# Row maxima over two PSUM banks in one operation, scores and exponentials in halves, in an attention and feed-forward kernel

## The chip, the cores and the metric

The kernel runs on one core of a Trainium2 chip. The metric is device time in microseconds of one execution; the time before is 758.14 us, the median of three runs (757.92 to 760.16). Names of engines in the profile: PE is TensorE's matmul, PEld its weight load, DVE is VectorE, ACT is ScalarE, POOL is GpSimd, SP is SyncE.

## The reference

Four batches of 256 tokens of width 256 pass through two layers, each a cross-attention over a context of 1601 rows and a feed-forward part. The change touches only the second cross-attention, which has 16 heads of width 16:

```python
q = _qdq(x) @ _qdq(wq).T + bq
kv = cond @ wkv.T + bkv                 # cond: 1601 rows per batch
k, v = jnp.split(kv, 2, axis=-1)
attn = jax.nn.softmax(jnp.einsum('bnhd,bmhd->bhnm', q, k) * scale, axis=-1)
o = jnp.einsum('bhnm,bmhd->bnhd', attn, v).reshape(B, N, C)
out = _qdq(o) @ _qdq(wp).T + bp         # _qdq rounds a row to 127 steps of its largest value
```

A softmax needs the maximum of each row of scores, so every score is made twice here: once with queries on the partitions, to take the maximum along the row, and once with keys on the partitions, to take exponentials and weigh the values.

## The kernel before, in words

The first 300 us hold the first layer (attention on 128 keys, then a routed feed-forward part with experts). After that comes the loop that the change is about. It is cut into 16 "quads", four for each batch, each of four heads. A quad has 13 steps, one for each tile of 128 keys (the last has 65). All engines walk the same list of steps, which is fixed when the program is built: `BESIDE` holds for each step the side jobs that are laid into it (keys and values of the next batch, queries, the feed-forward tail of the batch before) and the maxima of the quad after this one.

In step i of a quad, TensorE makes the scores of tile i in `scores` (two calls, two heads each, 256 query columns a head; line L1451), ScalarE takes exponentials of all 1024 columns in one ACTIVATE (L1874), and TensorE weighs the values with the exponentials of tile i - 1 in `weigh` (L1471). The scores lie in PSUM banks 2 and 3 for even i and 4 and 5 for odd i, so the scores of one step can be written while the exponentials of the step before are still read. `sc_mm` counts finished scores and `ex_rdy` finished exponentials.

The maxima are a stream beside this. A quad has 4 heads, 2 tiles of 128 queries and 4 chunks of 400 or 401 keys, so 32 score chunks. `max_scores` makes a chunk (L1362) in bank 0 or 1 in turn, and waits before it until the chunk two before has been reduced. `max_chunk` on VectorE (L2208) reduces it to one column. The semaphores are `mx_mm` (made) and `mx_rdy` (reduced). When all 32 are there, VectorE turns them into the shift of the next quad with five short operations (L2211 to L2219), TensorE turns that shift in `shift` (L1428) at the 13th step of the quad, and ScalarE copies it beside the queries (L1849).

Where the chunks stand within a step is set in two places. `schedule` spreads the 32 chunks of a quad over 13 steps in proportion to the room that each step has, and `pace` on TensorE spreads the chunks of a step over the columns of its other products. In eight quads (`QUARTERED`: 1, 5, 7, 9, 11, 13, 14, 15) each product with 128 stationary columns is issued as four with 32 columns, which run at the same time on four parts of the array.

The maxima of quad 0 are taken earlier, beside the experts. The last quad has no maxima beside it.

## Time and profile before

| | |
|---|---|
| median of three runs | 758.14 us |
| the profiled execution | 759.8 us |
| its span, first to last instruction | 758.0 us |
| mean granted TensorE clock | 0.982 |
| the loop of 16 quads, first to last exponential | 303.6 to 734.5 us |
| TensorE matmul busy over the span | 92% |
| VectorE busy over the span | 72% |
| ScalarE busy over the span | 51% |

The profile describes one execution. Times of rows are microseconds from the start of the span, durations of single instructions often ns. A matmul's row ends when its last result has left the array, so neighbouring rows overlap; a busy TensorE is not a TensorE without idle time. "[0.42 <-DVE small L2208]" behind a row means that the engine had been idle for 0.42 us before it, and that the end of this idle time came from the VectorE instruction of line 2208.

### The profile page before, as it was taken

Reading aid. Unit: us, or ns where it says so; the run is one execution under the profiler, and the core shown is the slowest. Engines: PE = TensorE matmul, PEld = TensorE weight load, DVE = VectorE, ACT = ScalarE, POOL = GpSimd, SP = SyncE. Lnnn points to the kernel's source line nnn. Section 1 sums busy time; section 2 is a strip of 40 time slices with the busy share of each in tenths; the row PEclk is TensorE's granted clock in tenths of the full one; section 3 lists DMA queues with packets and bytes.
Section 4 is the critical chain, followed back from the end, with each engine's and each line's share of the span. In section 5 each row is a group of like instructions: output and inputs, shape, how many; then the busy total and the mean of one; then the engine's idle time right before and its main releaser. Section 6 shows DMA issues by size and latency. Waiting matters only on the chain.

```text
span 758.0 us, 17871 instructions
## 1 busy us (share of the span) xinstructions
PE 697.6 (92%) x7365; PEld 424.8 (56%) x7367; DVE 545.8 (72%) x1203; ACT 388.3 (51%) x534; POOL 212.2 (28%) x203
## 2 busy tenths in 40 slices
PE   7999999988999897988998999989999999899987
PEld 4445767764878775345443556545545555355544
DVE  4977998653563654878887787878687778998824
ACT  2100444445644453566665574667476567565760
POOL 2398323231482305507007023005205003200000
PEclk9999999999999999999998899999899999999999
DMA  9900000203378927954834944902692900660000
GB/s 291 380 1 1 1 1 1 87 1 117 141 238 256 192 69 115 145 89 65 156 41 164 121 63 102 111 1 90 133 119 75 132 14 3 124 75 16 4 2 15
DMA packets 39996, 71.10 MB, mean 94 GB/s; under 512 B 6167, under 2 KB 27543, under 8 KB 39016
## 3 DMA queue, kind: packets, MB, share of 16 engines
q1 hardware_dynamic: 37464, 60.39, 37.8%
q0 software_dynamic: 2304, 7.89, 4.0%
q10 hardware_dynamic: 144, 1.64, 0.7%
q8 instruction: 61, 1.00, 0.6%
q14 instruction: 23, 0.19, 0.1%
HBM read 47.87 MB, written 22.03 MB: 92 GB/s over the span
## 4 chain that ended last, share of the span: by engine, by line
PE 60%; DVE 23%; ACT 4%; issue 4%; DMA 4%; POOL 3%; SPq 1%; DVEq 0%; POOLq 0%; ACTq 0%
PE ps L1136 12%; PE ps L1362 12%; PE ps L1471 11%; PE ps L1451 9%; DVE small L2208 6%; PE ps L1265 2%; POOL r L820 2%; PE ps L1060 2%; PE ps L1103 2%; PE ps L1091 2%; PE ps L1298 1%; ACT r L1874 1%; DVE small L2014 1%; DVE r L1982 1%; DMA r<-kscr 1%
## 5 line engine op out<-in xcount | busy, mean ns | idle before, releaser
L2208 DVE TENSOR_REDUCE small<-ps 128x1 f32<-128x400 f32 (+1 forms) x512 | 284.1, 572 | 86.3 <-PE ps L1362 80.1
L1874 ACT ACTIVATE r<-ps 128x1024 f32<-128x1024 f32 (+1 forms) x208 | 211.9, 1024 | 90.8 <-PE ps L1451 89.5
L1362 PE MATMUL ps<-r 96*32 96x400 bf16 (+3 forms) x1163 | 177.6, 341 | 12.2 <-DVE small L2208 6.4
L1471 PE MATMUL ps<-r 128*17 128x256 f32 (+1 forms) x1664 | 132.5, 389 | 3.4 <-ACT r L1874 2.7
L1451 PE MATMUL ps<-r 99*32 99x256 bf16 (+1 forms) x2048 | 129.3, 274 | 0.4 <-ACT r L1849 0.4
L1362 PEld LDWEIGHTS ps<-r 96*32 96x32 bf16 (+1 forms) x1163 | 52.5, 95 | 106.5 <-DVE small L2208 66.3
L1451 PEld LDWEIGHTS ps<-r 99*32 99x32 bf16 (+1 forms) x2048 | 87.0, 97 | 28.5 <-issue 4.6
L901 POOL TENSOR_TENSOR r<-r 128x401 bf16<-128x401 f32 (+3 forms) x72 | 66.5, 955 | 87.7 <-ACT r L1699 86.8
L1136 PE MATMUL ps<-wkvT,r 128*128 128x256 f32 (+2 forms) x256 | 57.0, 393 | 1.1 <-ACT r L1790 1.1
L1471 PEld LDWEIGHTS ps<-r 128*17 128x17 f32 (+1 forms) x1664 | 35.6, 97 | 37.0 <-issue 23.4
L1136 PE MATMUL ps<-r,wkvT 128*32 128x400 f32 (+2 forms) x236 | 52.4, 502 | 1.4 <-DVE x L2020 0.9
L829 POOL TENSOR_TENSOR r<-r,small 128x1024 f32<-128x1024 f32 x16 | 30.1, 1901 | 67.3 <-DVE small L2015 67.3
L938 POOL TENSOR_TENSOR small<-small 128x2 f32<-128x2 f32 x4 | 2.8, 700 | 162.5 <-DVE small L2301 162.5
L1136 PEld LDWEIGHTS ps<-wkvT,r 128*128 128x128 f32 (+2 forms) x256 | 38.7, 175 | 10.2 <-ACT r L1790 1.3
L820 POOL TENSOR_TENSOR r<-r 64x512 f32<-64x512 f32 x32 | 40.5, 1265 | 13.5 <-DVE r L1989 11.0
L1676 ACT ACTIVATE r<-r 128x1024 f32<-128x1024 f32 x16 | 16.1, 1048 | 49.0 <-DVE r L2005 49.0
L1710 ACT ACTIVATE r<-ps 128x512 f32<-128x512 f32 (+1 forms) x28 | 15.9, 567 | 43.2 <-PE ps L1136 43.1
L1698 ACT ACTIVATE r<-ps,bk 128x400 f32<-128x400 f32 (+1 forms) x32 | 19.1, 596 | 35.9 <-PE ps L1136 35.9
L1656 ACT ACTIVATE r<-ps 128x512 f32<-128x512 f32 x32 | 17.4, 594 | 38.5 <-PE ps L1076 38.5
L1060 PEld LDWEIGHTS ps<-r 128*128 128x128 f32 x256 | 33.6, 192 | 1.8
L1060 PE MATMUL ps<-r 128*128 128x128 f32 x256 | 33.7, 275 | 0.0
L1265 PE MATMUL ps<-r 128*128 x120 | 29.2, 385 | 2.3 <-ACT r L1750 1.9
(258 smaller groups left out, 943.2 us busy)
## 6 DMA issues: line engine op xcount, KB each, us to landing
r<-kscr SPq DMA_DIRECT2D x90, 200.1 KB, 9.3
kscr<-r SPq DMA_DIRECT2D x18, 400.2 KB, 3.6
r<-in_ctx_dram SPq DMA_DIRECT2D x3, 1601.0 KB, 6.7
r<-xscr SPq DMA_DIRECT2D x14, 256.0 KB, 5.6
yscr<-r SPq DMA_DIRECT2D x14, 256.0 KB, 2.8
xscr<-hT SPq DMA_DIRECT2D x1, 2432.0 KB, 21.8
kscr<-r POOLq DMA_DIRECT2D x6, 400.2 KB, 4.6
r<-qscr SPq DMA_DIRECT2D x18, 128.0 KB, 5.0
```

Of the source, the lines that this page charges most:

```text
L820: nc.gpsimd.tensor_tensor(q, q, ropet[n % 2][at, :], ALU.add).then_inc(q_rdy, 1)
L829: nc.gpsimd.tensor_tensor(sm[t % 2][:, heads, :], sm[t % 2][:, heads, :], rec0[t % 2][:, heads].unsqueeze(2).to_broadcast([P, H // 2, K0]) ...
L901: last = nc.gpsimd.tensor_tensor(into[:, a:a + n], kf[s][:, a:a + n], of[:, a:a + n], ALU.subtract)
L1060: last = mm(bank(g)[:, k * K0:(k + 1) * K0], qf(h)[:, at], kf0[h % 2][:, b * K0:(b + 1) * K0], start=False, stop=True, skip_group_check=True)
L1136: last = mm(into[r:z], weights[:, r:z], moving, start=k == 0, stop=k == steps - 1, skip_group_check=width < P)
L1265: last = mm(bank(2 + n % 2)[:, t * D:(t + 1) * D], xsT[:, t, k, :], gu[:, k, bass.ds(owners[n][t], D)], start=k == 0, stop=k == FC - 1)
L1362: last = mm(bank(ca % 2)[r:r + width, 0:m], qst[0:SROWS, h, q0 + r:q0 + r + width], kst[0:SROWS, s % 2, h % HALF, a:a + m], start=True, st ...
L1451: last = mm(bank(2 + 2 * (i % 2), 2)[r:z, k * LQ:(k + 1) * LQ], kst[0:SROWS + 3, s % 2, h % HALF, kt * P + r:kt * P + z], qst[0:SROWS + 3, ...
L1471: last = mm(bank(6)[32 * k:32 * k + VW, 0:LQ], vx[0:n, b % 2, kt, h, :], pr[i % 3][0:n, k * LQ:(k + 1) * LQ], start=kt == 0, stop=kt == KT ...
L1698: fn(kf[s][:, a:a + n], bank(bnk)[:, 0:n], ACT.Identity, bias=bk[:, s % 2:s % 2 + 1])
L1874: fn(pr[i % 3][0:n, :], bank(2 + 2 * (i % 2), 2)[0:n, :], ACT.Exp, scale=SCALE1)\
L2208: v.tensor_reduce(mxc[quad % 2][:, n:n + 1], bank(ca % 2)[:, 0:m], AX_X, ALU.max).then_inc(mx_rdy, 1)
```

## The change

In quads 1 to 15, two chunks of maxima are now made into two neighbouring banks (0 and 1, or 4 and 5, in turn), and one VectorE operation reduces both to two columns. Chunks are paired 0 with 1 (401 columns read in each) and 2 with 3 (400 in each). The second pair of banks for this is taken from the scores: the scores of two heads now lie in bank 2, those of the other two in bank 3, the same two banks in every step. The exponentials are taken in two ACTIVATEs of 512 columns, and each half waits for its own half of the scores. The maxima of quad 0 stay single. The spread over the steps now goes by pairs.

```diff
+MAX_PAIRS = [((0, 400), 401), ((801, 1201), 400)]
...
-            until = round(NMAX * done / sum(work))
-            for n in range(placed, until):
+            until = 2 * round(NMAX * done / sum(work) / 2)
+            for n in range(placed, until, 2):
                 put(i, "max", quad, n)
...
+def max_count(quad, n):
+    return n + 1 if quad == 0 else NMAX + (quad - 1) * NMAX // 2 + n // 2 + 1
+def max_bank(quad, n):
+    return 0 if max_count(quad, n) % 2 == 1 else 4
...
-                eng.wait_ge(sc_mm, KT * (quad - 3))
+                eng.wait_ge(sc_mm, 2 * KT * (quad - 3))
...
-                if ca >= 2:
-                    pe.wait_ge(mx_rdy, ca - 1)
-                a, m = CH[c]
-                for r in range(0, P, width):
-                    last = mm(bank(ca % 2)[r:r + width, 0:m], qst[0:SROWS, h, q0 + r:q0 + r + width],
-                              kst[0:SROWS, s % 2, h % HALF, a:a + m], start=True, stop=True)
+                if quad == 0:
+                    if n >= 2:
+                        pe.wait_ge(mx_rdy, n - 1)
+                    spans = [(bank(n % 2), *CH[c])]
+                else:
+                    pe.wait_ge(mx_rdy, max(NMAX, max_count(quad, n) - 2))
+                    starts, m = MAX_PAIRS[c // 2]
+                    spans = [(bank(max_bank(quad, n) + k), a, m) for k, a in enumerate(starts)]
+                for bnk, a, m in spans:
+                    for r in range(0, P, width):
+                        last = mm(bnk[r:r + width, 0:m], qst[0:SROWS, h, q0 + r:q0 + r + width],
+                                  kst[0:SROWS, s % 2, h % HALF, a:a + m], start=True, stop=True)
                 last.then_inc(mx_mm, 1)
...
-                    if i >= 2:
-                        pe.wait_ge(ex_rdy, i - 1)
+                if i >= 1:
+                    pe.wait_ge(ex_rdy, 2 * i - 1 + first // 2)
...
-                        last = mm(bank(2 + 2 * (i % 2), 2)[r:z, k * LQ:(k + 1) * LQ],
+                        last = mm(bank(2 + first // 2)[r:z, (k - first) * LQ:(k - first + 1) * LQ],
...
-                if first == 2:
-                    last.then_inc(sc_mm, 1)
+                last.then_inc(sc_mm, 1)
...
-                pe.wait_ge(ex_rdy, i + 1)
+                pe.wait_ge(ex_rdy, 2 * i + 2)
...
-                        act.wait_ge(sc_mm, i + 1)
-                        if i >= 3:
-                            act.wait_ge(av_mm, i - 2)
-                        fn(pr[i % 3][0:n, :], bank(2 + 2 * (i % 2), 2)[0:n, :], ACT.Exp, scale=SCALE1)\
-                            .then_inc(ex_rdy, 1)
+                        for half in range(2):
+                            act.wait_ge(sc_mm, 2 * i + half + 1)
+                            if i >= 3 and half == 0:
+                                act.wait_ge(av_mm, i - 2)
+                            fn(pr[i % 3][0:n, 512 * half:512 * half + 512], bank(2 + half)[0:n, :], ACT.Exp,
+                               scale=SCALE1).then_inc(ex_rdy, 1)
...
-                v.tensor_reduce(mxc[quad % 2][:, n:n + 1], bank(ca % 2)[:, 0:m], AX_X, ALU.max).then_inc(mx_rdy, 1)
+                if quad == 0:
+                    made, into = bank(n % 2)[:, 0:CH[c][1]], mxc[0][:, n:n + 1]
+                else:
+                    made = bank(max_bank(quad, n), 2).rearrange("p (k n) -> p k n", k=2)[:, :, 0:MAX_PAIRS[c // 2][1]]
+                    into = mxc[quad % 2][:, n:n + 2]
+                v.tensor_reduce(into, made, AX_X, ALU.max).then_inc(mx_rdy, 1)
```

On TensorE, the first steps of quad 12 (not quartered) stand in this order before. L1362 is a chunk for the maxima, L1451 scores of four heads, L1471 the weighing, L1480 a turn of the outputs.

```order
L1362 MATMUL ps<-r 128x400
L1451 MATMUL ps<-r 128x256 x4
L1362 MATMUL ps<-r 128x400
L1471 MATMUL ps<-r 17x256 x4
L1362 MATMUL ps<-r 128x401
L1451 MATMUL ps<-r 128x256 x4
L1362 MATMUL ps<-r 128x400
L1471 MATMUL ps<-r 17x256 x4
L1362 MATMUL ps<-r 128x400 x2
L1451 MATMUL ps<-r 128x256 x4
L1471 MATMUL ps<-r 17x256 x4
L1362 MATMUL ps<-r 128x401
```

Before, the chunks stand one by one among the other products. The same steps after the change, where L1378 is the chunk, L1467 the scores and L1486 the weighing:

```order
L1378 MATMUL ps<-r 128x400 x2
L1467 MATMUL ps<-r 128x256 x4
L1486 MATMUL ps<-r 17x256 x4
L1378 MATMUL ps<-r 128x401 x2
L1467 MATMUL ps<-r 128x256 x4
L1486 MATMUL ps<-r 17x256 x4
L1378 MATMUL ps<-r 128x400 x2
L1467 MATMUL ps<-r 128x256 x4
L1486 MATMUL ps<-r 17x256 x4
```

A step with one pair now has it at its start, ahead of the scores, and nothing between scores and weighing.

On ScalarE, one stretch from the end of quad 13 to quad 14 before, where L1874 is the exponential, L1849 the copy of the shift and L1857 the copy of the weighed values:

```order
L1849 ACTIVATE r<-ps 3x4x256
L1874 ACTIVATE r<-ps 65x1024
L1874 ACTIVATE r<-ps 128x1024
L1857 ACTIVATE r<-ps 128x256
L1874 ACTIVATE r<-ps 128x1024 x11
```

The same stretch after it (L1890, L1864 and L1872 in their place):

```order
L1864 ACTIVATE r<-ps 3x4x256
L1890 ACTIVATE r<-ps 65x512 x2
L1890 ACTIVATE r<-ps 128x512 x2
L1872 ACTIVATE r<-ps 128x256
L1890 ACTIVATE r<-ps 128x512 x22
```

Nothing has moved there; each exponential has become two of half the width.

## Rows read from the trace of the kernel before

**Rows 1.** The page, part 1: busy time of each engine over the span.
```profile
PE 697.6 (92%) x7365; PEld 424.8 (56%) x7367; DVE 545.8 (72%) x1203; ACT 388.3 (51%) x534; POOL 212.2 (28%) x203
```

**Rows 2.** Busy time by quad: stretch, length, engines, clock, DMA; quads 1, 3, 8, 12, all sixteen.
```profile
core 0: us, PE busy (x) PEld busy (x) DVE busy (x) ACT busy (x) POOL busy (x), PEclk, DMA share, GB/s
...
332.90:360.10 27.20, 23.00 (x484) 13.57 (x476) 23.04 (x47) 17.29 (x22) 14.46 (x15) 0.94 0.30 46
...
383.90:416.50 32.60, 28.50 (x226) 13.53 (x229) 26.72 (x54) 19.08 (x24) 14.79 (x15) 0.91 0.28 97
...
535.70:567.30 31.60, 31.50 (x258) 16.84 (x262) 23.36 (x54) 19.16 (x24) 0.00 (x0) 0.93 0.89 146
...
650.40:673.20 22.80, 21.68 (x219) 10.10 (x218) 20.75 (x51) 15.18 (x16) 0.00 (x0) 1.00 0.95 156
...
sum 430.90, PE 403.94 PEld 218.26 DVE 339.41 ACT 270.93 POOL 90.42; mean PE 25.25 PEld 13.64 DVE 21.21 ACT 16.93 POOL 5.65
```

**Rows 3.** Waits within the loop, 303 to 735 us: us, times, longest.
```profile
ACT r L1874 <- PE ps L1451: 89.5, 132, 3.4
...
DVE small L2208 <- PE ps L1362: 71.0, 144, 7.0
PEld ps L1362 <- DVE small L2208: 66.0, 149, 1.5
...
PE ps L1428 <- DVE nst L2219: 9.9, 6, 2.7
PEld ps L1471 <- ACT r L1874: 9.9, 23, 0.8
PE ps L1362 <- DVE small L2208: 6.4, 13, 1.0
```

**Rows 4.** Groups by shape: busy us, mean ns of one; idle before, releaser.
```profile
L2208 DVE TENSOR_REDUCE small<-ps 128x1 f32<-128x400 f32 x384 | 214.8, 572 | 58.1 <-PE ps L1362 53.7
L1874 ACT ACTIVATE r<-ps 128x1024 f32<-128x1024 f32 x192 | 195.8, 1025 | 90.2 <-PE ps L1451 89.2
...
L2004 DVE TENSOR_REDUCE small<-ps 128x8 f32<-128x1024 f32 x16 | 19.5, 1218 | 1.6 <-PE ps L1060 1.3
...
L1656 ACT ACTIVATE r<-ps 128x512 f32<-128x512 f32 x32 | 17.4, 594 | 38.5 <-PE ps L1076 38.5
```

**Rows 5.** Timeline of quad 12 (not quartered): start, length, instructions, idle before.
```profile
650.38 1.02 ACT L1874 ACTIVATE r<-ps 128x1024 f32<-128x1024 f32 x1 [0.60 <-PE ps L1451]
...
652.45 0.28 PEld L1362 LDWEIGHTS ps<-r 96*128 96x128 bf16 x2 [0.42 <-DVE small L2208]
...
652.81 0.60 PE L1451 MATMUL ps<-r 99*128 99x256 bf16 x4
652.83 1.06 DVE L2208 TENSOR_REDUCE small<-ps 128x1 f32<-128x400 f32 x2 [0.26 <-PE ps L1362]
...
653.34 0.62 PE L1471 MATMUL ps<-r 128*17 128x256 f32 x8
653.45 1.02 ACT L1874 ACTIVATE r<-ps 128x1024 f32<-128x1024 f32 x1 [0.60 <-PE ps L1451]
...
653.90 0.34 PE L1362 MATMUL ps<-r 96*128 96x401 bf16 x1
...
656.65 1.02 ACT L1874 ACTIVATE r<-ps 128x1024 f32<-128x1024 f32 x1 [0.52 <-PE ps L1451]
```

**Rows 6.** Timeline of quad 1 (quartered): exponentials of three steps in a row.
```profile
351.07 1.02 ACT L1874 ACTIVATE r<-ps 128x1024 f32<-128x1024 f32 x1 [0.62 <-PE ps L1451]
...
352.29 1.02 ACT L1874 ACTIVATE r<-ps 128x1024 f32<-128x1024 f32 x1 [0.19 <-PE ps L1451]
...
353.51 1.02 ACT L1874 ACTIVATE r<-ps 128x1024 f32<-128x1024 f32 x1 [0.19 <-PE ps L1451]
```

**Rows 7.** Timeline of ScalarE in quad 15, which has no maxima.
```profile
726.07 1.94 ACT L1874 ACTIVATE r<-ps 128x1024 f32<-128x1024 f32 x2 [0.25 <-PE ps L1451]
728.26 1.94 ACT L1874 ACTIVATE r<-ps 128x1024 f32<-128x1024 f32 x2 [0.25 <-PE ps L1451]
```

**Rows 8.** Timeline at the end of quad 3: the shift of quad 4.
```profile
406.63 3.65 POOL L901 TENSOR_TENSOR r<-r 128x401 bf16<-128x401 f32 x4
...
407.69 0.82 DVE L2215 TENSOR_SCALAR nst<-small 128x8 bf16<-128x8 f32 x1
...
411.56 1.01 PE L1428 MATMUL ps<-identb,nst 128*3 128x128 bf16 x8 [2.73 <-DVE nst L2219]
```

**Rows 9.** Busy time in the four stretches of the loop at half clock: one, and all.
```profile
410.60:420.80 10.20, 9.24 (x44) 4.97 (x45) 4.65 (x8) 3.44 (x4) 3.09 (x3) 0.50 0.81 190
...
sum 23.80, PE 22.84 PEld 11.64 DVE 10.67 ACT 9.60 POOL 8.61; mean PE 5.71 PEld 2.91 DVE 2.67 ACT 2.40 POOL 2.15
```

More of the change, by code:

```diff
@@ L1352, in max_scores @@
                 h = 4 * (quad % 4) + u // 2
-                ca = 8 * len(CH) * quad + n
                 if n == 0:
@@ L2204, in max_chunk @@
             def max_chunk(quad, n):
-                m = CH[n % len(CH)][1]
-                ca = 8 * len(CH) * quad + n
-                dve.wait_ge(mx_mm, ca + 1)
-                v.tensor_reduce(mxc[quad % 2][:, n:n + 1], bank(ca % 2)[:, 0:m], AX_X, ALU.max).then_inc(mx_rdy, 1)
-                if n == 8 * len(CH) - 1:
-                    dve.wait_ge(mx_rdy, ca + 1)
+                c, ca = n % len(CH), max_count(quad, n)
+                dve.wait_ge(mx_mm, ca)
+                if quad == 0:
[4 more added lines that the diff above has]
+                v.tensor_reduce(into, made, AX_X, ALU.max).then_inc(mx_rdy, 1)
+                if ca == max_count(quad, NMAX - 1):
+                    dve.wait_ge(mx_rdy, ca)
                     link(v.tensor_reduce(mx1, mxc[quad % 2].rearrange("p (u c) -> p u c", u=8), AX_X, ALU.max))
```

## The prediction, made before the changed kernel was run

> **What bounds the kernel now.** I read the busy times first, then the same by quad, then the waits, then single steps. Over the span TensorE is busy 92% of the time, VectorE 72%, ScalarE 51% [rows 1]. That suggests a kernel bound by TensorE, but a matmul's row holds the time its last column takes to leave the array, so the share overstates it. By quad it looks different [rows 2]: in quad 12 VectorE is busy 20.75 of 22.8 us (91%), in quad 1 23.04 of 27.2 (85%), in quad 8 only 23.36 of 31.6 (74%), where keys and values of the next batch give TensorE much other work. ScalarE is busy 270.9 of 430.9 us in the loop, so it has 160 us to spare.
>
> The waits say how the two meet [rows 3]. In the loop VectorE waits 71.0 us, 144 times, for a chunk to reduce, and TensorE waits 66.0 + 6.4 us, 162 times, for a reduction that frees a bank. Each waits for the other about half a microsecond at a time. That is not one engine at its limit, but a hand-over of single chunks through two banks that costs both.
>
> One stretch shows it [rows 5]. The weights of a chunk are loaded at 652.45 after 0.42 us of waiting for a maximum; VectorE had waited 0.26 us before its own next one. Four steps of quad 12 take 656.65 - 650.38 = 6.27 us, 1.57 us each. In quad 1 [rows 6] a step with two single chunks takes 353.51 - 352.29 = 1.22 us. That is TensorE's own work and no more: the scores of four heads take 0.43 us (the row's 0.60 less 0.17 of drain), which the next row in rows 5 confirms roughly (652.81 to 653.34 holds the scores and 0.1 of waiting), the weighing 0.43, two chunks 0.17 each (0.34 less 0.17): 1.20.
>
> **What the change does, part by part.**
>
> *Maxima in pairs, VectorE's side.* 480 reductions of 400 columns (15 quads with 32) become 240 of 800. A reduction of 400 columns takes 572 ns and one of 1024 columns 1218 [rows 4], so a column costs (1218 - 572) / 624 = 1.035 ns and 800 columns 572 + 400 x 1.035 = 986 ns. No row shows a read over two banks, so I bound it: 1144 (no saving, twice 572) above and 900 below (986 less the 0.08 that two reductions in a row overlap, 2 x 0.57 - 1.06 in rows 5). I take 986, since it lies between two rows of the same operation. VectorE saves 480 x 0.572 - 240 x 0.986 = 38 us of busy time, at the ends 0 and 59. VectorE isn't at its limit, so this isn't the gain by itself.
>
> *Maxima in pairs, the hand-over.* The number of hand-overs halves, and TensorE may be two pairs ahead, about 2 us of VectorE's work where it was 1.1. What can be won is TensorE's true idle time at the chunks. The rows of matmuls themselves show 6.4 us of it, but a matmul's row ends 0.17 us after its last column went in, so each of the 162 waits hides 0.17 us more: 6.4 + 162 x 0.17 = 34 us. That is the most this term can give; the least is 0.
>
> I size it by kind of step. The schedule has 48 steps without any side job in the quads that are not quartered. These now take 1.57 us. After the change they hold 16/13 = 1.23 pairs: TensorE 0.43 + 0.43 + 1.23 x 0.34 = 1.28 us, VectorE 1.23 x 0.986 = 1.21 us. Taking 1.29, they gain 0.28 each: 48 x 0.28 = 13 us. Of the other 34 - 13 = 21 us of waiting, spread over steps with keys, values and tails and over the quartered quads, I take a bit under half, 9 us: the steps of quad 1 in rows 6 have no such wait to lose. Term: -22 us (0 to -34).
>
> *Exponentials in halves, ScalarE's side.* An ACTIVATE on 512 columns from PSUM takes 594 ns, on 1024 it takes 1025 [rows 4]. Two halves are 1188, 163 ns more. Two in a row overlap: 1.94 us for two [rows 7], so 0.11 less than 2 x 1.025. With that overlap a step costs 0.96 to 0.98 against 0.92, only 0.06 more. Over 208 steps ScalarE gets 12 to 34 us more work against 160 us of idle time. It is hidden as long as the step is longer than about 1.2 us.
>
> The Trainium skill says the same with its own figures ("ScalarE: Activation LUTs", What ACT_TABLE_LOAD costs: an ACTIVATE with immediate operands takes 186 ns and 0.833 ns for each column, and neighbours overlap by about 93 ns). By it the second instruction adds 93 ns a step, 19 us of ScalarE's time in all, between the two ends that the rows give. It speaks against the change, and only the idle time above makes it free.
>
> *Scores in one buffer.* This is the price on the path. Until now the scores of step i + 1 needed the exponentials of step i - 1. Now each half needs the same half of step i. From the issue of the first half: 0.21 (half of 0.43) + 0.17 of drain + 0.05 to start ScalarE + 0.59 + 0.05 back = 1.07 us until that bank is free. For the second half, ScalarE begins 0.49 us after the first and ends 0.59 later, 1.57 us after the first half's issue; since it is issued 0.21 later itself, a step under 1.36 us makes it wait, until the halves have moved apart and the loop runs at some 1.2 to 1.25 us. What stands behind the waiting scores on TensorE is the weighing, the next pair and the side jobs, so VectorE is then fed late too. Two kinds of steps feel it: the 39 without a side job in quartered quads with maxima, near 1.22 us now, which may lose up to 0.14 each (5 us), and the 44 or so behind a keys or values job, where ScalarE first has 0.6 to 1.2 us of copies to do and the second half comes up to 0.3 us later than before (13 us). Most of that falls into the time TensorE has a pair to make. I take +5 us (0 to +18). In quad 15, without maxima, the step is now (728.26 - 726.07) / 2 = 1.095 us [rows 7], bound by ScalarE; in halves it is 1.07 to 1.1, so nothing.
>
> *The shift at the end of a quad.* At the end of quad 3 TensorE waits 2.73 us for the shift [rows 8], because a short VectorE operation takes 0.82 us while POOL works beside it. This depends on POOL's work at that place, which the change doesn't touch; VectorE reaches the last maximum earlier, TensorE reaches the shift earlier too. I take 0 (-5 to +5).
>
> *The clock.* In the loop 23.8 us run at a granted clock of 0.50, 1.2 GHz instead of 2.4 [rows 9]; the longest stretch, 10.2 us, begins just as TensorE stands before the shift of rows 8. If all of it went, up to 12 us would come back; if one more such stretch came, 5 would be lost. I take -2. The Trainium skill describes it the same way round ("TensorE: Matmul & The Clock Gate", Part 1: the throttled state is the default, and activity releases it), by which shorter waits make such stretches rarer; by that rule in full the sum would be 10 us lower, and that is one of the cases below.
>
> *Waits on SP.* The stacking of keys waits for the same point in the scores, with the count doubled. Nothing moves.
>
> **The sum.** -22 + 0 + 5 + 0 - 2 = -19 us against the profiled execution's 759.8 us, so 740.8. The median of the runs is 1.7 us below that execution: 739 us.
>
> **Rivals.**
>
> *A. The forecast*: the waits at the chunks shrink by more than half, the new score waits give a quarter of it back: 739 us, its own range 729 to 750. For it: the hand-over waits in rows 3 and the gap between 1.57 and 1.28 us a step. Chance 0.60.
>
> *B. TensorE's other work is the bound in most quads.* In quad 8 TensorE's rows fill 31.50 of 31.6 us [rows 2]. If only the quads rich in VectorE's work (0, 2, 12, 14 and parts of 1, 3, 13) gained, and the score waits took what is won elsewhere, the sum is about -6 + 5 = -1: 757 us. Against it: even there the weight loads wait for maxima. Chance 0.09.
>
> *C. Slower: the single score buffer decides.* Place: the second half of the scores at L1467, waiting for the exponential of the step before at L1890. If ScalarE's work per step, 1.19 us with no overlap plus its copies, sets the step, the 83 steps named above lose 0.3 us each, 25 us, and a pair ahead of the scores instead of a chunk between scores and weighing means that nothing fills that wait on TensorE. With half of the gain left, 11 us: +14, so 772 us. It decides once the score waits cost more than 22 us in all, 0.11 us a step over 208 steps. Against it: 160 us of idle ScalarE and steps of 2.07 us on average (430.9 / 208). Chance 0.15.
>
> *D. More than forecast*: nearly all 34 us of waits go and the half-clock stretches become few (-8): -34 + 3 - 8 = -39, 719 us with the median's offset. For it: pairs give VectorE up to 59 us of room. Against it: the waits at the shift, which seem to bring the low clock, come from POOL. Chance 0.16.
>
> **How the numbers follow.** The likeliest case gives 739 us. Eight chances in ten: all of A, B, most of D: 722 to 759 us. This kernel's measurements tell a change of about 0.3% (2.3 us) from none. Faster by more than that: A, D and a little of B: 0.78. Within it: most of B: 0.07. Slower: C: 0.15.
>
> **What would show each step.** The reduction over two banks at 0.95 to 1.02 us, 240 of them. The wait of TensorE at L1378 for maxima, now 72.4 us in 162 cases, at 20 to 40 us in under 100. Plain steps of quad 12 at 1.25 to 1.35 us instead of 1.57, and quad 12 at 19.5 to 20.5 us instead of 22.8. The half exponential at 0.59 to 0.60 us. A wait of scores (L1467) for ScalarE (L1890), which the rows before don't have among the longest, at some 5 to 15 us in the table of waits. The wait before the shift at the end of quads 3, 7 and 11 unchanged at about 2 us. The prediction is wrong if quads 12 and 2 don't shorten (then hand-over wasn't the loss), or if the wait of scores for exponentials passes 25 us, or if quads with keys and values (4 to 11) gain as much as the others.

## The result

The changed kernel takes 752.02 us (median of 15 runs, 748.34 to 760.21), the kernel before 758.36 us beside it. The ratio is 0.992, 95% interval 0.9893 to 0.9947: faster by 6 us, where 739 us and 19 us were forecast. The sign was right. The range of eight chances in ten, 722 to 759 us, held the time, but it reached up to no gain at all; the likeliest case's own range, 729 to 750 us, did not. The gain is a third of what was forecast, and the first question is where the other 13 us went.

The first profile of the changed kernel fell into an execution in a slower state (granted clock 0.973), so the profile shown here is from a second set of runs of the same kernel, with a span of 753.8 us. Its loop, 424.3 us long, matches that of the first profile to 0.1 us.

Busy times of the changed kernel by quad, the same quads as [rows 2] and quads 4 and 15: stretch, length, busy time of PE, PEld, DVE, ACT and POOL, granted clock, share and rate of DMA.

```profile
335.70:360.80 25.10, 21.74 (x487) 12.46 (x480) 20.88 (x32) 18.07 (x35) 13.93 (x15) 1.00 0.33 50
...
383.60:414.80 31.20, 28.76 (x225) 13.69 (x224) 24.97 (x39) 19.66 (x37) 14.69 (x15) 0.91 0.34 104
414.80:447.40 32.60, 32.30 (x262) 16.58 (x260) 21.36 (x38) 19.94 (x38) 0.00 (x0) 0.93 0.91 113
...
533.40:563.90 30.50, 30.18 (x263) 15.64 (x262) 21.02 (x38) 19.81 (x37) 0.00 (x0) 1.00 0.90 147
...
648.80:670.90 22.10, 21.15 (x220) 10.02 (x222) 19.62 (x36) 15.98 (x30) 0.00 (x0) 1.00 0.92 151
...
715.90:731.00 15.10, 14.10 (x302) 6.17 (x301) 1.68 (x5) 14.23 (x27) 0.00 (x0) 1.00 0.01 2
sum 424.30, PE 404.31 PEld 213.57 DVE 312.23 ACT 283.73 POOL 90.51; mean PE 25.27 PEld 13.35 DVE 19.51 ACT 17.73 POOL 5.66
```

Against [rows 2] the loop went from 430.9 to 424.3 us. VectorE's busy time fell by 27 us and ScalarE's rose by 13. Quad 1 gained 2.1 us, quad 3 1.4, quad 8 1.1; in quads 1 and 8 the granted clock was 0.94 and 0.93 before and 1.00 now, so most of quad 1's gain and all of quad 8's is clock. Quad 12, which should have come to about 20 us, took 22.1 instead of 22.8. Quad 15 took 0.5 us longer than its 14.6 before. Quads 4 to 11 together took 233.9 us before and 234.0 after; the other eight went from 197.0 to 190.3 us. That is the pattern that the prediction had under rival B.

The waits of the changed kernel in its loop, to be read against [rows 3] (who waited for whom: us, times, longest):

```profile
DVE small L2228 <- PE ps L1378: 84.1, 118, 6.9
...
PEld ps L1378 <- issue: 32.7, 104, 0.8
...
PEld ps L1467 <- ACT r L1890: 23.5, 74, 0.5
PEld ps L1486 <- issue: 23.3, 107, 0.4
...
PEld ps L1378 <- DVE small L2228: 12.3, 29, 1.0
```

The wait that the change was to remove is nearly gone: weight loads of chunks waited 66.0 us for maxima, in 149 cases; now 12.3 us, in 29. Two others have come up. Scores wait 23.5 us for an exponential, in 74 cases, a wait that was not among the large ones before. And before a chunk the weight load is idle for 32.7 us, in 104 cases, waiting for nothing that the profile shows ("issue"). Before the change this row read 17.2 us in 51 cases (it stands further down): where the row had named a maximum, the weight load is now idle all the same. Not all of this idle time is lost, since the products of the weighing run meanwhile; the rows of a step show how much is.

Reductions and half exponentials (groups by shape: busy us, mean ns of one; idle before) answer to [rows 4]:

```profile
L1890 ACT ACTIVATE r<-ps 128x512 f32<-128x512 f32 x384 | 208.5, 597 | 69.9 <-PE ps L1467 66.5
L2228 DVE TENSOR_REDUCE small<-ps 128x2 f32<-128x802 f32 x120 | 118.7, 989 | 40.5 <-PE ps L1378 39.3
```

A reduction over two banks takes 989 ns, 986 were forecast; the half exponential 597 ns, against 594. Here is what a plain step of quad 12 looks like now, to be read against [rows 5] (timeline: start, length, instructions, idle before):

```profile
650.27 1.08 ACT L1890 ACTIVATE r<-ps 128x512 f32<-128x512 f32 x2
...
651.12 0.49 PEld L1467 LDWEIGHTS ps<-r 99*128 99x128 bf16 x4
651.29 0.60 PE L1467 MATMUL ps<-r 99*128 99x256 bf16 x4
651.49 0.99 DVE L2228 TENSOR_REDUCE small<-ps 128x2 f32<-128x800 f32 x1 [0.45 <-PE ps L1378]
651.71 1.09 ACT L1890 ACTIVATE r<-ps 128x512 f32<-128x512 f32 x2 [0.36 <-PE ps L1467]
...
651.82 0.63 PE L1486 MATMUL ps<-r 128*17 128x256 f32 x8
652.38 0.11 PEld L1378 LDWEIGHTS ps<-r 96*128 96x128 bf16 x2 [0.42 <-issue]
652.38 0.52 PE L1378 MATMUL ps<-r 96*128 96x401 bf16 x2
```

The scores start at 651.29 and the weighing at 651.82, 0.53 us later, though the scores are 0.43 us of work. The pair starts 0.56 us after the weighing, which is 0.43 of work. From one exponential to the next (650.27, 651.71) the step takes 1.44 us, 0.23 of it in these two pauses, and VectorE and ScalarE each wait in every step. So TensorE alone sets this step, and it isn't computing all the time. The weights behind the second pause are loaded only when it ends (652.38, with the product), while those of the scores are loaded 0.17 us ahead of them (651.12 for 651.29). The forecast step was 1.29 us, with 1.23 pairs in it.

### The profile page after: what moved, and what is told of

It reads as the page before. It is cut to its first block, busy times and chain, and to the rows that moved or that the text cites. A ratio compares the mean times of both kernels' runs of the same rounds, so it can differ in the third digit from the quotient of the medians.

```text
span 758.3 us, 17840 instructions
## 1 busy us (share of the span) xinstructions
PE 705.5 (93%) x7370; PEld 425.1 (56%) x7370; DVE 521.1 (69%) x963; ACT 401.2 (53%) x742; POOL 212.4 (28%) x203
## 4 chain that ended last, share of the span: by engine, by line
PE 63%; DVE 15%; issue 12%; ACT 4%; DMA 4%; SPq 1%; POOL 1%; POOLq 0%; DVEq 0%; ACTq 0%
PE ps L1147 13%; PE ps L1378 9%; PE ps L1486 9%; PE ps L1467 8%; PE ps L1024 4%; DVE small L2228 4%; PE ps L1276 2%; PE ps L1071 2%; PE ps L1114 2%; PE ps L1031 2%; PE ps L1102 2%; ACT r L1890 2%; PE ps L1309 1%; DVE small L2030 1%; DMA r<-kscr 1%
## 5 line engine op out<-in xcount | busy, mean ns | idle before, releaser
L2228 DVE TENSOR_REDUCE small<-ps 128x2 f32<-128x800 f32 (+3 forms) x272 | 252.8, 940 | 95.9 <-PE ps L1378 93.6
L1890 ACT ACTIVATE r<-ps 128x512 f32<-128x512 f32 (+1 forms) x416 | 225.8, 596 | 70.6 <-PE ps L1467 66.8
L1378 PE MATMUL ps<-r 96*32 96x400 bf16 (+3 forms) x1166 | 139.3, 341 | 3.9 <-DMA r<-kscr 3.0
L1467 PE MATMUL ps<-r 99*32 99x256 bf16 (+1 forms) x2048 | 137.1, 275 | 4.7 <-ACT r L1890 2.2
L1486 PE MATMUL ps<-r 128*17 128x256 f32 (+1 forms) x1664 | 132.4, 388 | 0.3 <-ACT r L1890 0.3
L1467 PEld LDWEIGHTS ps<-r 99*32 99x32 bf16 (+2 forms) x2048 | 78.7, 97 | 57.6 <-ACT r L1890 23.5
L1378 PEld LDWEIGHTS ps<-r 96*32 96x32 bf16 (+1 forms) x1166 | 46.2, 97 | 69.6 <-issue 33.3
L1147 PE MATMUL ps<-wkvT,r 128*128 128x256 f32 (+2 forms) x256 | 55.3, 391 | 1.1 <-ACT r L1805 1.1
L1486 PEld LDWEIGHTS ps<-r 128*17 128x17 f32 (+1 forms) x1664 | 37.3, 97 | 25.6 <-issue 23.4
L1147 PEld LDWEIGHTS ps<-wkvT,r 128*128 128x128 f32 (+2 forms) x256 | 36.9, 170 | 13.9 <-issue 4.8
L1725 ACT ACTIVATE r<-ps 128x512 f32<-128x512 f32 (+1 forms) x28 | 15.8, 566 | 42.1 <-PE ps L1147 42.0
```

What stands on the lines that cost most here:

```text
L1147: last = mm(into[r:z], weights[:, r:z], moving, start=k == 0, stop=k == steps - 1, skip_group_check=width < P)
L1378: last = mm(bnk[r:r + width, 0:m], qst[0:SROWS, h, q0 + r:q0 + r + width], kst[0:SROWS, s % 2, h % HALF, a:a + m], start=True, stop=True)
L1467: last = mm(bank(2 + first // 2)[r:z, (k - first) * LQ:(k - first + 1) * LQ], kst[0:SROWS + 3, s % 2, h % HALF, kt * P + r:kt * P + z], qs ...
L1486: last = mm(bank(6)[32 * k:32 * k + VW, 0:LQ], vx[0:n, b % 2, kt, h, :], pr[i % 3][0:n, k * LQ:(k + 1) * LQ], start=kt == 0, stop=kt == KT ...
L1890: fn(pr[i % 3][0:n, 512 * half:512 * half + 512], bank(2 + half)[0:n, :], ACT.Exp, scale=SCALE1).then_inc(ex_rdy, 1)
L2228: v.tensor_reduce(into, made, AX_X, ALU.max).then_inc(mx_rdy, 1)
```

## The experiments

Three theories stood. S: the single score buffer costs about 15 us, not 5. T: the gain at the chunks was sized too high because of the pauses. And a third, that ScalarE's extra work alone is the price. Every kernel below ran beside the kernel before on the same chip, and each ratio is to that one.

**The changed kernel again.**

> The changed kernel again, beside the others of this call. Both theories expect 750 to 753 us, 6 us below the kernel before. It serves as the profile of an undisturbed execution, and to see whether the waits of the scores for the exponentials (L1467 for L1890) and the missing waits for maxima have the same size as in the first profile.

Measured: 753.31 us, ratio 0.9875 (0.9817 to 0.9933). Its profile is the one above. The two sets of runs agree within their intervals.

**One score buffer and halves, single maxima.** The kernel before, with this edit:

```diff
-                        last = mm(bank(2 + 2 * (i % 2), 2)[r:z, k * LQ:(k + 1) * LQ],
+                        last = mm(bank(2 + first // 2)[r:z, (k - first) * LQ:(k - first + 1) * LQ],
...
-                    if i >= 2:
-                        pe.wait_ge(ex_rdy, i - 1)
+                if i >= 1:
+                    pe.wait_ge(ex_rdy, 2 * i - 1 + first // 2)
...
-                        fn(pr[i % 3][0:n, :], bank(2 + 2 * (i % 2), 2)[0:n, :], ACT.Exp, scale=SCALE1)\
+                        for half in range(2):
+                            act.wait_ge(sc_mm, 2 * i + half + 1)
+                            fn(pr[i % 3][0:n, 512 * half:512 * half + 512], bank(2 + half)[0:n, :],
```

> The kernel before with one part of the change: scores in banks 2 and 3 in every step, exponentials in halves; the maxima stay single, in banks 0 and 1. Theory S (the single score buffer was under-priced: about +15 us, not +5): slower than the kernel before by 12 to 18 us. Theory T (the gain at the chunks was over-priced, because TensorE must pause between products on the whole array and the weighing on 17 columns whether or not it waits for a maximum; the score buffer costs what was forecast): slower by 3 to 6 us.

Measured: 761.41 us, ratio 1.0037 (1.0001 to 1.0072), so 3 us slower than the kernel before by the ratio, 5 by the medians. Its sum over the loop and its waits:

```profile
sum 430.60, PE 403.50 PEld 206.70 DVE 338.37 ACT 283.25 POOL 90.45; mean PE 25.22 PEld 12.92 DVE 21.15 ACT 17.70 POOL 5.65
```

```profile
PEld ps L1362 <- DVE small L2208: 61.2, 141, 1.5
...
PEld ps L1451 <- ACT r L1874: 25.7, 75, 0.9
```

The wait of the scores is here in full (25.7 us in 75 cases), so it comes from the buffer and not from the pairs. But the price in the runs is not the 12 to 18 us of theory S. The next kernel tells why the two differ.

**Halves with two score buffers, single maxima.** As above, but with `bank(2 + 2 * (i % 2) + half)`, and scores that wait for the exponentials of step i - 2.

> The kernel before with exponentials in halves only; scores keep their two buffers (banks 2 to 5), maxima stay single. It holds ScalarE's extra work without the wait for a buffer. Theory S: within 3 us of the kernel before, since the wait for the buffer is the price. A rival to it (ScalarE's longer work per step is the price, with two buffers too): slower by 8 us or more.

Measured: 754.26 us, ratio 0.9958 (0.992 to 0.9996). Halves alone cost nothing in the runs. ScalarE's busy time in the loop rose from 270.9 to 281.4 us, and the weighing, which waits for it, waited 13.6 us where it had waited 12.6: the third theory has fallen. Between this kernel and the one before lies only the second buffer, and it is worth 761.4 - 754.3 = 7 us (6 by the two ratios).

**The changed kernel with short exponentials.** The other columns of the exponentials are left at old values.

```diff
-                            fn(pr[i % 3][0:n, 512 * half:512 * half + 512], bank(2 + half)[0:n, :], ACT.Exp,
+                            fn(pr[i % 3][0:n, 512 * half:512 * half + 256], bank(2 + half)[0:n, 0:256], ACT.Exp,
```

> The changed kernel with each half exponential on 256 of its 512 columns, so 0.38 us instead of 0.60; the other columns keep old values. It takes the score waits away by a shorter exponential. Theory S: faster than the changed kernel by 12 to 16 us, and the wait of L1467 for ScalarE nearly gone from the table. Theory T: faster by 2 to 5 us, and steps of quad 12 without side jobs stay at 1.44 us.

Measured: 742.70 us, ratio 0.9769 (0.9714 to 0.9824), 11 us below the changed kernel beside it, between the two expectations. The wait fell to 7.3 us in 29 cases, the plain steps of quad 12 stayed at 1.44 us, and quad 15 fell from 15.1 to 12.3 us, part of which is ScalarE's own time and not the buffer's. So neither S nor T alone: the buffer costs 7 us by the two kernels before this one and at most 11 by this one, which leaves a shortfall at the chunks.

**The first pair between the halves of the scores.** One line of the changed kernel is left out:

```diff
                     if quad < QUADS:
-                        pace(1)
                         scores(quad, kt, 0)
                         pace(2 * LQ)
```

> The changed kernel with the first pair of a step put between the two halves of the scores instead of ahead of both (the pair is TensorE work of 0.34 us that fills the time until the second bank is free). Theory B (the score buffer costs about 10 us of the loop, and in quartered quads it is TensorE's order that exposes it): plain steps of quad 1 at 1.22 us again instead of 1.30, the wait of L1466 for ScalarE under 8 us instead of 23.5 + 2.2, and 5 to 9 us faster than the changed kernel. Rival (the wait only moves, to the weighing, which needs the same exponential): within 2 us of the changed kernel, and the wait appears at the weighing.

Measured: 755.28 us, ratio 0.9956 (0.9924 to 0.9987), no better than the changed kernel, and perhaps worse. Its waits:

```profile
PEld ps L1467 <- ACT r L1889: 43.5, 125, 1.0
PE ps L1467 <- ACT r L1889: 8.4, 17, 1.1
```

Neither theory held as a whole. The wait didn't shrink and didn't go to the weighing; at the scores it doubled. But the row overstates it. In the plain steps of the quartered quads, its 0.20 us lie under running products: these steps take 1.24 us on average, against 1.31 in the changed kernel, and those of quad 1 take the 1.22 that the first theory expected. In quad 12 the row stands for something else:

```profile
651.34 0.63 PE L1486 MATMUL ps<-r 128*17 128x256 f32 x8
...
651.89 0.11 PEld L1467 LDWEIGHTS ps<-r 99*128 99x128 bf16 x2 [0.42 <-ACT r L1889]
```

From the weighing to the next product it is 0.55 us and the weight load is idle for 0.42, as above between the weighing and a pair. It is the same pause; the row now names the exponential, because the scores wait for one. The 2 us won in the quartered quads are lost again in the steps with a shift or side jobs. (The span of its profile, 746.1 us, is short because only 6.8 us of its loop ran at half clock, against 20.5 before the edit; the runs decide.)

**Small products beside the weighing, and apart from it.** Four tiny products of the weighing's shape (17 stationary columns, into four groups of 32 partitions) are added in steps 3 to 13 of the quads on 128 columns. They write unused columns. The two kernels differ only in the place.

```diff
+                    def tile_visit(quad, kt):
+                        if quad not in QUARTERED and kt >= 2:
+                            for k in range(4):
+                                mm(bank(6)[32 * k:32 * k + VW, 256:320], wintT[:, 1, 0, 0:VW],
+                                   wintT[:, 1].rearrange("p c n -> p (c n)")[:, 0:64], start=False, stop=False,
+                                   skip_group_check=True)
...
                     if quad < QUADS:
                         pace(1)
+                        tile_visit(quad, kt)          # apart
                         scores(quad, kt, 0)
...
                             weigh(KT * quad + kt - 1)
+                            tile_visit(quad, kt)      # beside, in the other kernel
```

> The changed kernel with four small products added to steps 3 to 13 of the eight quads on 128 columns (17 stationary columns each, 64 moving bfloat16 columns, into unused columns of bank 6), right behind the weighing, whose products have the same shape. About 0.03 to 0.1 us of TensorE work in each of 88 steps. Theory G (a pause of 0.1 us into and 0.13 us out of products on a part of the array): no new pause, 0 to 5 us slower than the changed kernel. Rival (the pauses belong to the weighing's own weights in float32): the same here.

> The same four small products, but between the pair and the first scores, where the products before and behind stand on the whole array. Theory G: both pauses come once more, 0.2 us in each of 88 steps: plain steps of quad 12 at 1.65 to 1.75 us instead of 1.44, and 12 to 20 us slower than the kernel with the same products beside the weighing. Rival (the pauses belong to the weighing itself, not to the change of shape): within 3 us of that kernel.

Measured: beside 755.31 us, ratio 0.9932 (0.9899 to 0.9965), as the changed kernel. Apart 773.46 us, ratio 1.0185 (1.0119 to 1.0252). The same work costs 18 us more in the other place. Apart, one step of quad 12 (L1616 are the small products):

```profile
663.96 0.63 PE L1486 MATMUL ps<-r 128*17 128x256 f32 x8
664.52 0.51 PE L1378 MATMUL ps<-r 96*128 96x400 bf16 x2
664.96 0.21 PE L1616 MATMUL ps<-wintT 128*17 128x64 bf16 x4
...
665.10 0.61 PE L1467 MATMUL ps<-r 99*128 99x256 bf16 x4
...
665.64 0.63 PE L1486 MATMUL ps<-r 128*17 128x256 f32 x8
```

From weighing to weighing this is 1.68 us, against 1.47 in the kernel with the products beside it (1.44 in the changed kernel):

```profile
651.71 0.63 PE L1486 MATMUL ps<-r 128*17 128x256 f32 x8
...
652.15 0.21 PE L1616 MATMUL ps<-wintT 128*17 128x64 bf16 x4
652.30 0.52 PE L1378 MATMUL ps<-r 96*128 96x400 bf16 x2
652.65 0.60 PE L1467 MATMUL ps<-r 99*128 99x256 bf16 x4
...
653.18 0.63 PE L1486 MATMUL ps<-r 128*17 128x256 f32 x8
```

Beside, the small products start 0.44 us after the weighing, with no pause. Apart, the pair that takes 0.35 us when scores follow takes 0.44 until the small products start, and these, 0.03 us of work, take 0.14 until the scores start. The pause belongs to the change of shape on the array, about 0.1 us in each direction, and comes whoever waits for what. It isn't the weighing's float32 weights, since the small products are bfloat16. 88 steps times 0.21 us are 18 us, the measured difference. Whether emptying the array or a weight load that can't run ahead fills the 0.1 us, these kernels don't separate. The Trainium skill has the rule ("TensorEngine Tiling (Array Packing)", Tiling Modes, Key Properties): a change of the tiling mode drains TensorE, a change of tile within a mode doesn't. The traces agree: 0.1 us at each change between the two shapes, and none between the weighing and the small products.

**All quads quartered.** `QUARTERED = tuple(range(16))`, in the changed kernel, in the kernel before, and together with the pair between the scores. All products have the weighing's shape then, so no change of shape is left in the plain steps.

> The changed kernel with all 16 quads on 32-column products. In quads on 128 columns, 0.1 us stands before each weighing and 0.13 us behind it, put down to issue; in quartered quads there is none. Theory G (this gap is a pause between products on the whole array and products on a part of it, and it is what kept a plain step of quad 12 at 1.44 us where 1.29 were forecast): plain steps of quad 12 at 1.25 to 1.30 us, the gaps of weighing and pairs in those quads gone (20 us of them now), the loop 8 to 18 us shorter at equal clock. Rival (the gap stays, or the quartered keys and values cost as much): within 3 us.

> The kernel before with all 16 quads on 32-column products. Theory G: most of the gaps lie under waits for maxima here, so it gains less than the changed kernel does from the same edit: 0 to 6 us faster. Rival (the gaps are independent of those waits): it gains as much as the changed kernel does.

> Both edits of the changed kernel together: the pair between the halves of the scores, and all quads quartered. If both theories hold, the gains add: 13 to 25 us faster than the changed kernel, 730 to 740 us. If the score wait returns once steps are shorter, it is no more than 3 us better than the better of the two.

Measured: 790.97 us (ratio 1.0396, 1.0339 to 1.0454), 802.42 us (1.0554, 1.0494 to 1.0613) and 790.45 us (1.0418, 1.0359 to 1.0477). All expectations missed by 30 us and more: something not in them is at work. In the timeline of quad 10 of the first:

```profile
626.63 0.34 PE L1378 MATMUL ps<-r 96*32 96x401 bf16 x1
...
631.67 0.13 PEld L1378 LDWEIGHTS ps<-r 96*32 96x32 bf16 x7 [4.95 <-issue]
631.67 0.86 PE L1378 MATMUL ps<-r 96*32 96x401 bf16 x7 [4.70 <-issue]
```

TensorE issues one of the eight products of a pair and then stands still for 4.7 us with no semaphore between it and the next. There are seven such stops in the loop, of 3.8 to 6.3 us, one in each of quads 0, 2, 4, 6, 8, 10 and 12, and about where each ends a stretch at half clock begins, of 6.8 us in six cases and 3.4 in the last (here at 630.4 us). The loop has 47.8 us at half clock, against 20.5 in the changed kernel.

**All quads quartered, small key transfers.** The changed kernel with all quads quartered, and the transfers that stack the keys cut from 1601 to 32 keys from quad 4 on, so that most keys stay those of the first batch.

```diff
-                eng.dma_start(kst[g * DH:(g + 1) * DH, s % 2, heads],
-                              kscr[s % 2, j].rearrange("(h d) k -> d h k", d=DH)[:, heads])\
+                eng.dma_start(kst[g * DH:(g + 1) * DH, s % 2, heads, 0:KEYS if quad < 4 else 32],
+                              kscr[s % 2, j].rearrange("(h d) k -> d h k", d=DH)[:, heads, 0:KEYS if quad < 4 else 32])\
```

> The changed kernel with all quads quartered, and with the stacking transfers of keys from quad 4 on cut to 32 of 1601 keys (the rest of the keys stay those of the first batch). With full transfers TensorE stopped seven times for 4 to 6 us in the middle of a product, waiting for nothing that the profile shows, each time while these transfers ran and a fetch of instructions was under way. Theory F (four times the instructions need more fetches, and these stand behind the key transfers): the long stops from quad 4 on are gone, the loop is 25 to 40 us shorter than with full transfers, and below the changed kernel's 424 us. Rival (the stops come from the number of instructions alone): they stay, and the loop with them.

Measured: 744.22 us, ratio 0.9788 (0.9717 to 0.986), 47 us less than with full transfers. Quads 0, 10 and 12, first with full transfers, then with small ones:

```profile
305.80:342.10 36.30, 27.55 (x524) 16.00 (x512) 23.01 (x39) 18.06 (x34) 10.19 (x9) 0.86 0.76 122
...
620.90:655.60 34.70, 29.68 (x587) 18.35 (x591) 17.66 (x27) 18.38 (x34) 0.00 (x0) 0.90 0.43 55
...
680.90:708.50 27.60, 21.88 (x487) 13.83 (x491) 19.90 (x38) 15.94 (x30) 0.00 (x0) 0.94 0.79 136
```

```profile
306.60:340.60 34.00, 28.32 (x524) 16.88 (x512) 23.00 (x39) 18.07 (x34) 10.16 (x9) 0.85 0.78 131
...
585.70:612.70 27.00, 26.68 (x591) 16.11 (x594) 17.66 (x27) 18.39 (x35) 0.00 (x0) 1.00 0.05 14
...
638.00:659.20 21.20, 19.38 (x474) 11.73 (x478) 19.65 (x36) 15.90 (x30) 0.00 (x0) 1.00 0.19 63
...
sum 412.70, PE 384.14 PEld 223.67 DVE 312.40 ACT 283.29 POOL 90.61; mean PE 24.01 PEld 13.98 DVE 19.53 ACT 17.71 POOL 5.66
```

The number of matmuls is the same, 9914. Quad 0, whose transfers weren't cut, still takes 34.0 us, quads 10 and 12 take 27.0 and 21.2 where they took 34.7 and 27.6. From quad 4 on there is no stop left. So the stops need both, many instructions and key transfers at the same time. With them out of the way the other expectation holds too: quad 10 is 2.3 us and quad 12 0.9 us shorter than in the changed kernel, and the loop 412.7 us long. Part of that is that the transfers are gone, which this kernel can't separate. The pause itself can be seen to be gone in a step of quad 12:

```profile
644.60 0.52 PE L1378 MATMUL ps<-r 96*32 96x400 bf16 x8
...
644.94 0.62 PE L1467 MATMUL ps<-r 99*32 99x256 bf16 x16
...
645.38 0.61 PE L1486 MATMUL ps<-r 128*17 128x256 f32 x8
...
645.82 0.52 PE L1378 MATMUL ps<-r 96*32 96x401 bf16 x8
```

Scores to weighing and weighing to pair are 0.44 us each, where they were 0.53 and 0.56, and the step is 1.22 us instead of 1.44.

**Two buffers in quad 15.** The changed kernel, with the second score buffer given back where no maxima need the banks:

```diff
+def score_bank(i, half):
+    return 2 + half + (2 * (i % 2) if i >= KT * (QUADS - 1) else 0)
...
-                    pe.wait_ge(ex_rdy, 2 * i - 1 + first // 2)
+                    pe.wait_ge(ex_rdy, (2 * i - 1 if quad < QUADS - 1 else 2 * i - 3) + first // 2)
```

> The changed kernel with two score buffers in quad 15, which has no maxima beside it and where banks 4 and 5 lie idle. Quad 15 took 14.6 us before, 15.1 with one buffer and 14.2 with halves in two buffers. Theory S2 (the single buffer costs 10 us in the loop, 0.9 of it here): 0.5 to 1 us faster in the trace of quad 15, not to be told from none in the runs. Rival (ScalarE's two instructions are the bound there): quad 15 stays at 15.1.

Measured: 751.55 us, ratio 0.9884 (0.9815 to 0.9953). Quad 15 in its profile:

```profile
712.90:726.80 13.90, 13.09 (x294) 7.32 (x294) 1.68 (x5) 13.52 (x28) 0.00 (x0) 1.00 0.01 2
```

13.9 us instead of 15.1, a bit more than expected. Of the kernels that leave nothing out it has the lowest time, though the runs can't tell it from the changed kernel. It also shows what the buffer costs where nothing else disturbs: 1.2 us in a quad of 13 steps, 0.09 us a step.

## Why the forecast was too high, step by step

Some of the runs' difference is clock. Time at half clock in the loop: 23.8 us before [rows 9], 20.5 in the changed kernel, 10.2 with halves in two buffers, 3.4 with one buffer and single maxima. It costs up to half its length: quad 4 took 32.6 us with 4.7 us at half clock and 30.5, with none, in the kernel with the small products beside the weighing. If half of each is taken off the loop, the four kernels stand at 419.0, 414.1, 420.8 and 428.9 us. That is an estimate, from one profile each.

The runs give a second one. Each has its span and its mean granted clock, and so the time that it lost to the clock, (1 - clock) times the span. Among runs of one kernel the time rises by 0.65 to 0.8 us for each us lost in this way (lines fitted to 11 to 23 runs of each of the four kernels). Where the loss is 10 us, these lines give 756.6 us before, 756.3 with halves in two buffers, 763.2 with one buffer and single maxima, and 752.9 for the changed kernel. The change then falls into parts (us, rounded):

| part | forecast | loop at equal clock | runs, by their ratios to before | runs at equal clock |
|---|---|---|---|---|
| halves, two buffers | 0 | +2 | -3 | 0 |
| second buffer taken away | +5 | +8 | +6 | +7 |
| pairs over two banks | -22 | -15 | -9 (-12 by the second set of runs) | -10 |
| clock | -2 | -2 | (in the others) | -2 |
| sum | -19 | -7 | -6 (-9) | -6 |

*Maxima in pairs, VectorE's side*: the duration was right, 989 ns against 986. The saving in busy time was 27 us, not 38: single reductions in a row overlap (two take 1.06 us in [rows 5], not 1.14), and the sum took each at its full length.

*Maxima in pairs, the hand-over*: this is the step that failed. The waits for maxima went, from 72.4 us in 162 cases to 12.8 in 31, further than forecast, but the time didn't go with them: 10 to 15 us were won, not 22. Two things in the sizing were wrong.

The first is the sum "0.43 + 0.43 + 1.23 x 0.34". It adds up products as if they could follow each other freely in these quads, as they do in quad 1 [rows 6], where all have one shape. It left out two pauses, 0.1 us before the weighing and 0.13 behind it. The small products showed that the pause is the change of shape. 48 steps times 0.15 us are 7 us: the whole shortfall of this term in the loop's profiles (22 against 15), and 7 of 12 by the runs at equal clock (22 against 10). By the schedule there are 43 such steps, not 48, which takes 1 to 2 us off the forecast.

The second is the 1.57 us that the 1.29 was set against. The four steps of [rows 5] hold eight chunks and a turn of the outputs, so they aren't plain steps. A plain step with two single chunks, in the same quad before the change:

```profile
662.40 1.02 ACT L1874 ACTIVATE r<-ps 128x1024 f32<-128x1024 f32 x1 [0.42 <-PE ps L1451]
...
662.47 0.63 PE L1471 MATMUL ps<-r 128*17 128x256 f32 x8
663.02 0.10 PEld L1362 LDWEIGHTS ps<-r 96*128 96x128 bf16 x1 [0.42 <-DVE small L2208]
...
663.84 1.02 ACT L1874 ACTIVATE r<-ps 128x1024 f32<-128x1024 f32 x1 [0.42 <-PE ps L1451]
```

It takes 1.44 us, exactly as with a pair. The chunk starts 0.55 us after the weighing, as the pair does after the change, and the weight load is idle for the same 0.42 us; only its name has changed, from "<-DVE" to "<-issue". So in such a step the wait for a maximum was the pause, and there was nothing to win. What the pairs removed is the steps in which chunks piled up behind VectorE's other work. Over the 40 plain steps away from a shift in these quads, the average went from 1.61 to 1.42 us (from exponential to exponential, with half of the time at half clock taken off): 7 us, where 13 were forecast.

The trace of before had the pauses, in a row that wasn't read (L1471 is the weighing, L1362 a chunk; waits of the same loop as [rows 3]):

```profile
PEld ps L1471 <- issue: 23.4, 98, 0.5
...
PEld ps L1362 <- issue: 17.2, 51, 1.3
```

That is 23.4 us of idle weight loads before the weighing, in 98 cases, put down to issue; in the quads that aren't quartered, about 0.1 us of each is the pause.

*Scores in one buffer*: mechanism right, size too small, +6 to +8 instead of +5, within its bound of +18. In quad 1 two steps take 2.59 us where they took 2.44. But over all 32 plain steps away from a shift in quartered quads with maxima the average is 1.30 us before, 1.40 with one buffer and single maxima, and 1.31 in the changed kernel: a pair ahead of the scores gives back most of what the buffer costs there, so this part and the pairs don't simply add. That quad 15 would lose nothing was wrong: 0.5 us against before, 1.2 against two buffers.

*Exponentials in halves*: hidden, as forecast, with 13 us more ScalarE work, inside 12 to 34.

*The shift*: unchanged within a few tenths, as forecast. The matmuls wait 2.4 us for it at the end of quad 3, against 2.7 before, and a stretch of 10.2 us at half clock begins there as before.

*The clock*: nothing to tell from -2. The case in which half-clock stretches become few (rival D) has fallen: 20.5 us of them are left of 23.8.

*The rivals*: by its pattern, B came nearest. Quads 4 to 11, with keys and values, gained nothing in sum (233.9 and 234.0 us), and all of the gain lies in the other eight. C named the right wait and more than its 22 us of it, 25.7, but the kernel became faster: a wait in the table isn't a price, since much of it lies under other work.

Of the signs named in advance, quad 12 at 19.5 to 20.5 us, its steps at 1.25 to 1.35 us, the wait for maxima at 20 to 40 us and the score wait at 5 to 15 us missed (22.1, 1.44, 12.8, and 25.7 with its matmuls). The last also passed the 25 us that the prediction had set as a sign of being wrong.

What stays open: whether instruction fetches are what TensorE waits for in the stops of 4 to 6 us. The profile of the quartered kernel counts 1.31 MB in the instruction queue against 1.00 MB, and the stops need the key transfers. In each of the seven stops one transfer of the instruction queue falls, and TensorE goes on 1.2 to 1.8 us after it has ended. That fits, but no run changed the fetches alone. Open too is where the rest of the missing gain lies, 5 us by the runs at equal clock and none by the loop's profiles, and why these two differ (10 against 15 us for the pairs); the profiles are single executions.

## What to carry to other kernels

When a wait is taken away, read what else ends at the same place: an engine that waited for a semaphore may have had a pause of its own underneath, and the row with "issue" is where it will show. Before a wait is priced, compare the distance between the same two products where the row names a releaser and where it names none; if it is equal, there is nothing to win. Size a step after a change from the distance between starts of the same products in the same order, not by adding up their work. And a second buffer that looks dispensable by the engine's share may be what lets two engines slip past each other; taking it away here cost 7 us with ScalarE busy 66% of the loop.

## What the hardware showed that was not expected

A pause of 0.1 us each time TensorE goes from products on the whole array to products on a quarter of it or back: 18 us for 88 extra visits of 0.03 us of work.

Issuing the products of the other eight quads in quarters too (9914 matmuls instead of 7368) cost 38 us (790.97 against 753.31) while large transfers ran, in stops of 4 to 6 us in the middle of a group of products. With small transfers from quad 4 on it cost nothing (744.22 us). All seven stops fell into quads that were newly quartered, while key transfers ran.
